# Column sums of wkva as one-column matmuls, the last two pieces of a group taken by key unit, and the first head's key and query units on five and two banks

**Profiler page.** One profiled execution on the slowest core, in us unless ns is written; L12 is line 12 of the kernel. 1 busy time (PEld: TensorE's weight loads), 2 busy tenths in 40 slices (PEclk: granted clock), 3 DMA queues, 4 the chain that ended last, 5 costly groups with the idle time before them and its releaser, 6 DMA issues.

```text
span 2431.9 us, 36182 instructions; the slowest of 8 cores (2428.9 to 2431.9 us)
## 1 busy us (share of the span) xinstructions
PE 2336.1 (96%) x12588; PEld 1063.9 (44%) x12834; DVE 1379.5 (57%) x1628; ACT 1027.5 (42%) x1139; POOL 347.0 (14%) x472
## 2 busy tenths in 40 slices
PE   5799998999999999999999999999999999999996
PEld 2344443444444444444444443444444444444443
DVE  7668663787778777877787776110233334443225
ACT  2462113666666666666666675000222221112003
POOL 2100001222112222222122210000111101111110
PEclk9999999999999999999999999999999999999998
DMA  9954521659698787969786021834677777778765
GB/s 149 170 93 85 98 53 20 83 81 116 93 106 107 91 114 85 117 85 120 98 99 90 10 70 64 181 147 164 194 222 235 199 219 217 225 227 278 230 208 194
DMA packets 88223, 330.66 MB, mean 136 GB/s; under 512 B 48112, under 2 KB 52208, under 8 KB 71152
## 3 DMA queue, kind: packets, MB, share of 16 engines
q0 software_dynamic: 42128, 176.28, 46.3%
q1 hardware_dynamic: 45920, 152.06, 19.0%
HBM read 429.07 MB, written 92.27 MB: 214 GB/s over the span
## 4 chain that ended last, share of the span: by engine, by line
PE 92%; DVE 4%; issue 2%; ACT 1%; DMA 1%; DVEq 0%; POOL 0%; ACTq 0%; POOLq 0%
PE MB L1252 35%; PE Qb L819 11%; PE SL L758 9%; PE PC L841 9%; PE UP L322 7%; PE SL L767 6%; PE KVb L798 5%; PE KVb L805 4%; PE KA L264 4%; DVE wtmp L445 1%; DMA wkva_b<-wkva 1%; PE LG L1277 1%; DVE ot L1479 1%; PE SL L850 1%; PE MB L1263 1%
## 5 line engine op out<-in xcount | busy, mean ns | idle before, releaser
L910 ACT ACTIVATE PT<-SL,negB 128x1024 bf16<-128x1024 f32 x512 | 569.6, 1113 | 343.4 <-PE SL L767 197.9
L1009 DVE TENSOR_TENSOR acc<-acc,PT 128x1024 f32<-128x1024 f32 x416 | 527.4, 1268 | 57.6 <-ACT PT L910 30.2
L1252 PE MATMUL MB<-wp,ln2T 128*128 128x512 bf16 x2004 | 449.7, 379 | 2.3
L1252 PE MATMUL MB<-wp,out_all 128*128 128x512 bf16 x2005 | 440.4, 379 | 2.2
L819 PE MATMUL Qb<-q_cT,wqb 128*128 128x512 bf16 x1062 | 302.1, 382 | 9.0 <-issue 4.6
L758 PE MATMUL SL<-q_nT,k_nT 128*128 128x512 bf16 x1021 | 303.9, 379 | 4.4 <-DVE negB L993 1.6
L1252 PEld LDWEIGHTS MB<-wp,out_all 128*128 128x128 bf16 x2048 | 200.1, 98 | 240.7 <-issue 0.3
L1252 PEld LDWEIGHTS MB<-wp,ln2T 128*128 128x128 bf16 x2048 | 200.0, 98 | 239.9
L841 PE MATMUL PC<-PT,v 128*128 128x512 bf16 x991 | 297.8, 379 | 6.1 <-DVE oc L1016 1.7
L1495 DVE BATCH_NORM_STATS2 stt<-ofh 128x6 f32<-128x512 bf16 x128 | 88.9, 694 | 333.7 <-ACT ofh L1379 326.4
L1379 ACT CAST ofh<-MB 128x512 bf16<-128x512 f32 x64 | 37.4, 585 | 336.5 <-PE MB L1252 333.6
(11 more groups left out here) (167 smaller groups left out, 1888.6 us busy)
## 6 DMA issues: line engine op xcount, KB each, us to landing
wp<-wo_s SPq DMA_DIRECT2D x32, 2048.0 KB, 8.9
wp<-wb_s SPq DMA_DIRECT2D x32, 2048.0 KB, 10.7
wo_s<-wo POOLq DMA_DIRECT2D x16, 2048.0 KB, 24.2
wb_s<-wbt POOLq DMA_DIRECT2D x16, 2048.0 KB, 23.8
wqb<-wqb POOLq DMA_DIRECT2D x16, 1152.0 KB, 18.1
xp<-xb POOLq DMA_DIRECT2D x64, 256.0 KB, 10.1
x_own<-xt POOLq DMA_DIRECT2D x24, 512.0 KB, 25.6
wqa<-wqa POOLq DMA_DIRECT2D x12, 1024.0 KB, 9.0
```

The lines of the kernel that those rows point to most:

```text
L910: s.activation(out=PT[e % NPT], in_=SL[slot_of(r)][:], func=AF.Exp, bias=negB[h % 2], scale=CSCALE).then_inc(s_exp, 1)
L1009: v.tensor_tensor(out=acc_b if r == KT - 1 else acc_f, in0=acc_f, in1=PT[e % NPT], op=ALU.add).then_inc(s_add, 1)
L1252: inst = t.matmul(MB[tt][:], act, WP[wplace(pc)][:, k2, :], start=(k == 0), stop=(k == 31 and st < 2))
```

**Starting point.**

| what | before |
|---|---|
| median of the runs (lowest) | 2433.25 us (2432.83) |
| the profiled execution: its time, its span | 2433.45 us, 2431.9 us |
| TensorE matmuls busy, share of the span | 2336.1 us, 96% |
| VectorE, ScalarE busy | 1379.5 us (57%), 1027.5 us (42%) |
| chain of waits: TensorE, VectorE, issue, ScalarE, DMA | 92%, 4%, 2%, 1%, 1% |
| matmul into UP (L322), 128x512 | 382 ns each |
| one-column matmul into SK (L271) | 163 ns each |
| weight load of 128 columns | 98 ns each |
| TensorE busy in 0 to 20, 20 to 40, 40 to 60, 60 to 80 us | 5.05, 15.48, 13.21, 9.59 us |
| TensorE busy in 360 to 400 us; granted clock | 32.71 us; 0.91 |

**Reference program.**

```python
# x: (4, 2048, 4096)
x = x + _layernorm(_L0_attn_ref(_layernorm(x), ...))
x = x + _layernorm(_L0_ffn_ref(_layernorm(x), ...))

# in the attention block
q_c = rmsnorm(h @ w_qa, g_qa)            # w_qa 4096 x 1536
q   = q_c @ w_qb                         # 32 heads, 128 + 64 columns each
kv  = h @ w_kva                          # w_kva 4096 x (512 + 64)
k_c, k_rope = rmsnorm(kv[..., :512], g_kva), kv[..., 512:]
k_nope, v = split(k_c @ w_kvb)           # 128 + 128 columns a head
out = softmax([q_nope, rope(q_rope)] @ [k_nope, rope(k_rope)].T / sqrt(192)) @ v
return out @ w_o
```

**Change tried.** Three things are changed. The column sums of wkva, which VectorE made by eight reductions and split into two bf16 parts for ten matmuls, are now made by TensorE alone: each block of 128 rows by 128 columns of wkva is loaded as weights and multiplied by one column of ones into SK; in the first group each piece of wkva is now issued ahead of its piece of x. In the other groups the pieces 6 and 7 are taken together, one key unit after the other, and VectorE takes the squares of x of the last piece ahead of the copies out; the first two query units wait for fewer key units. The first norm of the queries is taken before the last query unit is copied out. In the prologue of head 0 the key and value units rotate over five banks (KVP) and the query units over two (QP), in a new order. Tiles and semaphores that are no longer used are removed.

```diff
@@ -264,13 +258,14 @@
         return t.matmul(key_bank(n, j)[:], wkva_b[:, k, key_cols(j)],
                         x_chunk(n, k), start=(k == 0), stop=(k == DK - 1))
 
-    def t_wkva_sums(t):
-        t.wait_ge(s_wsum, 1)
-        for j in range(5):
-            for i in range(2):
-                inst = t.matmul(SK[:, j:j + 1], wcol[i][:, key_cols(j)],
-                                ones128[:, 0:1], start=(i == 0), stop=(i == 1))
-        inst.then_inc(s_wcs, 1)
+    def t_wkva_sums(t, p):
+        for k in range(PK * p, PK * p + PK):
+            for j in range(5):
+                inst = t.matmul(SK[:, j:j + 1], wkva_b[:, k, key_cols(j)],
+                                ones128[:, 0:1], start=(k == 0 and j == 0),
+                                stop=(k == DK - 1 and j == 4), skip_group_check=True)
+        if p == NPC - 1:
+            inst.then_inc(s_wcs, 1)
 
     def t_x_squares(t, n):
         t.wait_ge(s_xtr, NPC * (n + 1))
...
@@ -291,31 +286,35 @@
 
     def t_group(t, n):
         for p in range(NPC):
-            t.wait_ge(s_xin[p], 16 * (n + 1))
             if n == 0:
                 t.wait_ge(s_wkva[p], 16)
+                t_wkva_sums(t, p)
+            t.wait_ge(s_xin[p], 16 * (n + 1))
+            if n >= 1 and p == NPC - 2:
+                continue
+            k0 = PK * p if n == 0 or p < NPC - 1 else PK * p - PK
             if p < NPC - 1:
-                for k in range(PK * p, PK * p + PK):
+                for k in range(k0, PK * p + PK):
                     for j in range(5):
                         t_key_mm(t, n, j, k)
             else:
                 for j in range(5):
-                    for k in range(PK * p, PK * p + PK):
+                    for k in range(k0, PK * p + PK):
                         inst = t_key_mm(t, n, j, k)
                     inst.then_inc(s_kmm, 1)
             if n >= 1 and p == 0:
                 t_x_squares(t, n - 1)
             if n >= 1 and p == 2:
                 t_key_squares(t, n - 1)
-        if n == 0:
-            t_wkva_sums(t)
 
     def t_q_unit(t, n):
         f, c = divmod(n, 2)
         if c == 0:
             t.wait_ge(s_wqa[f % 3], 16 * (f // 3 + 1))
         if n == 0:
-            t.wait_ge(s_kout, 5 * NG)
+            t.wait_ge(s_kout, 5 * NG - 5)
+        if n == 1:
+            t.wait_ge(s_kout, 5 * NG - 4)
         if n >= 2:
             t.wait_ge(s_qraw, n - 1)
         for k in range(DK):
...
@@ -325,9 +324,13 @@
                 t_x_squares(t, NG - 1)
             if k == 7 and n == 1:
                 t_key_squares(t, NG - 1)
+            if k == 19 and n == 2 * QRK - 1:
+                t_q_squares(t, n - 1)
         inst.then_inc(s_qmm, 1)
         if c == 0:
             t.wait_ge(s_qws, f + 1)
+            if n == 0:
+                t.wait_ge(s_kout, 5 * NG)
             t.matmul(CSQ[:, f:f + 1], qcol[f % 2][0], ones128[:, 0:1],
                      start=True, stop=False)
             t.matmul(CSQ[:, f:f + 1], qcol[f % 2][1], ones128[:, 0:1],
...
@@ -345,7 +348,7 @@
             t_group(t, n)
         for n in range(2 * QRK):
             t_q_unit(t, n)
-            if n >= 1:
+            if 1 <= n < 2 * QRK - 1:
                 t_q_squares(t, n - 1)
 
 
...
@@ -428,26 +431,14 @@
         s_x_std(s, NG - 1)
         s.wait_ge(s_const, 32)
         for n in range(2 * QRK):
+            if n == 2 * QRK - 1:
+                s_q_norm(s, 0)
             s_q_out(s, n)
             if n == 0:
                 s_key_norm(s, NG - 1)
             if n == 1:
                 s_key_scale(s, NG - 1)
-        s_q_norm(s, 0)
-
-
-    def v_wkva_sums(v, p):
-        v.wait_ge(s_wkva[p], 16)
-        piece = wkva_b[:, PK * p:PK * p + PK, :].rearrange("p k f -> p f k")
-        if p == 0:
-            then_read(v, v.tensor_reduce(out=wacc, in_=piece, axis=AX.X, op=ALU.add))
-            return
-        then_read(v, v.tensor_reduce(out=wtmp, in_=piece, axis=AX.X, op=ALU.add))
-        then_read(v, v.tensor_tensor(out=wacc, in0=wacc, in1=wtmp, op=ALU.add))
-        if p == NPC - 1:
-            then_read(v, v.tensor_copy(out=wcol[0], in_=wacc))
-            v.tensor_tensor(out=wcol[1], in0=wacc, in1=wcol[0],
-                            op=ALU.subtract).then_inc(s_wsum, 1)
+
 
     def v_wkva_sums_out(v):
         v.wait_ge(s_wcs, 1)
...
@@ -573,9 +564,7 @@
         v.wait_ge(s_vc, 1)
         for n in range(NG):
             for p in range(NPC):
-                if n == 0:
-                    v_wkva_sums(v, p)
-                if p < NPC - 1:
+                if n >= 1 or p < NPC - 1:
                     v_x_squares(v, n, p)
                 if n >= 1 and p == 1:
                     v_x_var(v, n - 1)
...
@@ -587,13 +576,15 @@
             if n == 0:
                 v_wkva_sums_out(v)
             v_mean(v, n)
-            v_key_out(v, n, 0)
-            v_x_squares(v, n, NPC - 1)
-            for j in range(1, 5):
+            for j in range(5):
                 v_key_out(v, n, j)
+            if n == 0:
+                v_x_squares(v, n, NPC - 1)
         v_wqa_sums(v, 0)
         v_x_var(v, NG - 1)
         for n in range(2 * QRK):
+            if n == 2 * QRK - 1:
+                v_q_guard(v, 0)
             v_q_out(v, n)
             if n % 2 == 0 and n // 2 + 1 < QRK:
                 v_wqa_sums(v, n // 2 + 1)
...
@@ -601,7 +592,6 @@
                 v_key_guard(v, NG - 1)
                 v_krope(v, NG - 1)
                 v_key_scale(v, NG - 1)
-        v_q_guard(v, 0)
         v_q_guard(v, 1)
 
 
...
@@ -626,9 +616,9 @@
 
     def g_compress(g):
         for p in range(NPC):
-            g_x_piece(g, 0, p)
             g.dma_start(out=wkva_b[:, PK * p:PK * p + PK, 0:KVR + RD],
                         in_=wkva_d[:, PK * p:PK * p + PK, :]).then_inc(s_wkva[p], 16)
+            g_x_piece(g, 0, p)
         for n in range(1, NG):
             for p in range(NPC):
                 g_x_piece(g, n, p)
...
@@ -851,18 +841,58 @@
                             acc_b[:, c * 512:(c + 1) * 512], start=True, stop=True)
         inst.then_inc(s_sum, 1)
 
+    KVP = [KVb[:], SL[0][:, 512:1024], SL[0][:, 0:512], SL[1][:, 0:512],
+           SL[1][:, 512:1024], KVb[:], SL[1][:, 0:512], KVb[:]]
+    QP = [Qb[:], PC[:, 0:512]]
+
+    def t_first_kv(t, n):
+        if n in (2, 3):
+            t.wait_ge(s_qraw, 2 * QRK - 1)
+        elif n == 4:
+            t.wait_ge(s_qraw, 2 * QRK)
+        elif n >= 5:
+            t.wait_ge(s_kve, (1, 4, 6)[n - 5])
+        for i in range(4):
+            for k in range(KVK):
+                if n < 4 and i == 0:
+                    inst = t.matmul(KVP[n], wkvb_b[0][:, k, 0:ND],
+                                    k_cT[:, k, n * 512:(n + 1) * 512],
+                                    start=(k == 0), stop=(k == KVK - 1))
+                elif n >= 4:
+                    kt = (n - 4) * 4 + i
+                    inst = t.matmul(KVP[n][:, i * 128:(i + 1) * 128],
+                                    k_cT[:, k, kt * 128:(kt + 1) * 128],
+                                    wkvb_b[0][:, k, ND:2 * ND],
+                                    start=(k == 0), stop=(k == KVK - 1))
+        inst.then_inc(s_kvu, 1)
+
+    def t_first_query(t, u):
+        if u == 1:
+            t.wait_ge(s_rq, 1)
+        if u >= 2:
+            t.wait_ge(s_que, u - 1)
+        for k in range(QRK):
+            inst = t.matmul(QP[u % 2], wqb_b[0][:, k, QCOL[u]:QCOL[u] + 128],
+                            q_cT[:, k, u % 2 * 512:(u % 2 + 1) * 512],
+                            start=(k == 0), stop=(k == QRK - 1))
+        inst.then_inc(s_qu, 1)
+
     def t_prologue(t):
         t.wait_ge(s_wkvb[0], 16)
         t.wait_ge(s_kfin, NG)
-        for n in range(8):
-            t_kv_half(t, 0, 2 * n)
-            t_kv_half(t, 0, 2 * n + 1)
-            if n == 0:
+        for n in range(4):
+            t_first_kv(t, n)
+            if n == 2:
                 t_q_squares(t, 2 * QRK - 1)
-                t.wait_ge(s_wqb[0], 16)
-            if n == 1 or n >= 3:
-                u = 0 if n == 1 else n - 2
-                t_query_part(t, 0, u * QRK, (u + 1) * QRK)
+        t.wait_ge(s_wqb[0], 16)
+        for u in range(4):
+            t_first_query(t, u)
+        for n in range(4, 8):
+            t_first_kv(t, n)
+            if n < 6:
+                t_first_query(t, n)
+        t.wait_ge(s_kve, 8)
+        t.wait_ge(s_que, 6)
         t_guard(t, 0)
         t_scores(t, 0, 0)
 
...
@@ -896,7 +926,7 @@
         s.wait_ge(s_kvu, 8 * h + n + 1)
         dst = k_nT[h % 2] if n < 4 else v_sb[h % 2]
         s.copy(out=dst[:, (n % 4) * 512:(n % 4 + 1) * 512],
-               in_=KVb[:]).then_inc(s_kve, 1)
+               in_=KVb[:] if h >= 1 else KVP[n]).then_inc(s_kve, 1)
 
     def s_exps(s, h, r):
         e = 16 * h + r
...
@@ -945,6 +975,7 @@
 
     def v_query_out(v, p, u):
         c = u % 2
+        src = Qb[:] if p >= 1 else QP[c]
         v.wait_ge(s_qu, 6 * p + u + 1)
         if p == 0 and u < 2:
```

(10 more changed lines are left out.)

**Predicted.** TensorE was taken to carry 92% of the chain of waits, with loads limiting the first group. Gains of 14 us in waits before the attention and 7 us in the prologue made 21 us: 2433 - 21 = 2412 us, range 2404 to 2424 us.

**After the run.** New time over old: 0.9894, so faster.

| what | before | after |
|---|---|---|
| median of 20 runs (lowest) | 2432.9 us (2432.14) | 2405.24 us (2403.9) |
| the profiled execution: its time, its span | 2433.45, 2431.9 us | 2404.87, 2403.3 us |
| mean span of the eight cores in the profiled execution | 2430.0 us | 2401.8 us |
| TensorE matmuls busy | 2336.1 us (96%) | 2350.7 us (98%) |
| VectorE busy | 1379.5 us (57%) | 1336.2 us (56%) |

The ratio of the times is 0.9894, with a 95% interval of 0.9879 to 0.991: 27.7 us by the medians, faster, and within 2%.

A forecast was written before the change was run, and what follows sets the result against it.

The forecast's parts named there:

- The loads stay the limit of the first group: First group: TensorE starved by loads, 28.0 us behind those of wkva, and that stays: same bytes at the same pace.
- The sums hide under the loads: First group: the column sums become 160 one-column matmuls on TensorE, which run while x is still landing.
- The strongest way to no gain: First group: one-column matmuls cost 261 ns each, 5.2 us per piece, exceeding the gap by 2.7 us; time 2434 us.
- 15.2 us of waits before the attention, of which 14 come back: TensorE's waits for wcol_lo (3.9 us), kr_t (2.7) and k_cT (5.1 and 3.5); some 14 of 15.2 us expected back.
- The key units are ready sooner, so VectorE empties banks in time: Later groups: last two pieces unit by unit, first unit ready with 32 matmuls still to run; VectorE empties banks meanwhile.
- The prologue, 36.1 to 28.7 us, trimmed to a gain of 7: Head 0, first key unit to first scores: 24.7 us of work plus remaining waits, 7.4 us less, trimmed to 7.
- the 4 us allowed: Prologue of head 0: 1 us of waiting left at the norm and 3 us for the last copies and the guard.
- Attention simply starts earlier: Behind the prologue: attention is bound by TensorE and simply starts earlier, as do its casts.

**Why the prediction came out as it did.**

The measured outcome, 27.7 us less, has three causes of similar size, each taken alone on the kernel before. With only the column sums moved from VectorE to TensorE (and the two loads of a piece swapped) two runs took 2424.9 and 2426.4 us, 6.2 to 7.8 us less; in the profiled one the mean span of the cores was 9.3 us shorter. With only the last pieces taken by key unit and VectorE's copies in one run the kernel took 0.9958 of the time (0.9941 to 0.9974), 10.2 us. With only the prologue on more banks it took 0.9961 (0.9945 to 0.9976), 9.5 us. They add up to what the whole gives but for 1 to 2 us. All three take away time in which TensorE stood and waited or ran at half clock behind a wait, in an otherwise TensorE-bound kernel. The forecast was 21 us, to 2412 us; the time, 2405.2 us, lies in the range, near its lower end. Direction and places were right, and both terms of the sum, 14 us before the attention and 7 us in the prologue, were too small; they measured 19.5 and 10.1 us, and 1.4 us were given back behind them. The range held both misses, which went the same way.

- **The loads stay the limit of the first group: right.** The last piece ended at 68.1 us instead of 68.6 us in the mean of the cores; all but 0.5 us of the gain lies behind it.
- **The sums hide under the loads: right.** Twenty one-column matmuls with their weight loads take 0.5 us from their first to the next key matmul, and for most pieces that falls in the gap in which x is still landing (six of eight on core 4). The strongest way to no gain (load and pass one after the other, 261 ns each, 5.2 us a piece) had the price wrong tenfold. It took the mean lengths of the instructions as the distance between them; the matmuls start some 25 ns apart.
- **15.2 us of waits before the attention, of which 14 come back: mis-sized, 19.5 us by the first key unit of head 0.** (The 14 us were the 15.2 less a trim of 1.2.) Two things were missed. The larger is the clock: TensorE came out of its waits at half clock, 18 matmuls in 7.13 us, and the forecast priced only the standing still. With matmuls that nothing reads put into three of these waits, and all waits kept, the kernel took 2429.4 to 2430.5 us instead of 2433; the same 18 matmuls took 4.8 us up to the next row instead of 7.0, and the granted clock in 80 to 110 us was 1.00 instead of 0.93 to 0.97. The smaller is in the reading of the waits: a matmul row ends when it leaves the pipeline, about 0.16 us after the next one could have started (a row of one matmul is 0.38 us long, and matmuls in a row start 0.22 us apart), so each wait costs that much more than its row says. At a group's end the timeline of the kernel before shows 1.07 + 0.28 + 0.28 = 1.63 us in three waits; from the first squares of x in the second group to those in the third the changed kernel takes 36.26 us instead of 38.38, 2.12 us less, which is 1.63 + 3 x 0.16. Against these stands a wait that the forecast did not see: with TensorE earlier, the first query unit now waits 1.3 us for the sums of wqa.
- **The key units are ready sooner, so VectorE empties banks in time: right in effect, wrong in what does it.** With VectorE's order alone changed and TensorE's matmuls as they were, the kernel already took 0.9964 of the time (0.9949 to 0.9978), 8.8 of the 10.2 us. The squares of x, 1.7 us, had stood between the first and the second copy out of a group. By the start of the fourth group the order alone had won 6.3 us and all of this part 6.6 us, so taking the pieces by key unit gave nothing measurable at the group ends. With the looser waits it gives 2.2 us at the first query unit, of which a new wait takes 1.3 us back.
- **The prologue, 36.1 to 28.7 us, trimmed to a gain of 7: mis-sized, it takes 25.9 us.** The work was added from rows of 2.75 us for a query unit and 1.03 us for a key or value unit; laid end to end they start 2.59 and about 0.87 us apart, so fourteen units are 6 x 2.59 + 8 x 0.87 = 22.5 us and not 24.7. What remained around them was 3.4 us, close to the 4 us allowed. The 36.1 us of before held, beside the waits, 2.3 us of half clock: the four and the twelve matmuls behind the longest wait took 1.87 and 4.18 us instead of 1.03 and 2.75.
- **Attention simply starts earlier: right but for 1.4 us in the mean.** The first scores come 29.6 us and the end 28.2 us earlier. What is lost between is half clock behind the last waits: with twelve matmuls put into the last two waits ahead of the scores, the clock behind them was 1.00 on all cores, the stretch from the first scores to the end took 2022.1 us as in the kernel before, and the three runs took 2401.9 to 2402.5 us, where the changed kernel took 2403.9 to 2406.0.

How much each of the missed terms weighs before the attention is an account, not a run: 15.2 us of waits, some 1.6 us of pipeline in ten waits, 2.5 to 3 us of clock, less 1.3 us of the new wait and 0.2 us of a remaining one make 17.8 to 18.3 us, of 19.5 measured. Of the rest, 0.5 us is the last piece of the first group, which ended that much earlier; 0.7 to 1.2 us stay open, and one profiled execution of each kernel does not tell them from scatter.

**What to carry to other kernels.**

Price a wait of TensorE by three terms, as this case shows them: the idle time in the row, some 0.16 us of pipeline in front of it, and the matmuls at half clock behind it, which the waits view does not show and the granted clock by window does. Add up work by the distance between the starts of rows, never by their lengths. Before rearranging the matmuls, look at what stands between two copies out of PSUM on the engine that frees the banks: 1.7 us of other work there, in each of four groups, held up a TensorE-bound stage, and moving it alone made the kernel 8.8 us faster.

**What the runs showed of the hardware.**

Twenty one-column matmuls, each with its own load of 128 weight columns, cost 0.5 us. The weight loads of the last piece of the first group, and the 20 matmuls behind them, in the changed kernel:

```profile
63.09 0.76 PEld L264 LDWEIGHTS SK<-ones,wkva_b 128*128 128x128 bf16 x20
```

Twenty loads of 97 ns each by the mean take 0.76 us, and the 20 matmuls 0.64 us with a mean of 164 ns: the loads start (0.76 - 0.10) / 19 = 35 ns apart and the matmuls (0.64 - 0.16) / 19 = 25 ns, so both overlap several deep. The Trainium skill, "TensorE: Matmul & The Clock Gate", section "Wait — 56ns, not 53.3ns?", states that start-to-start never falls below about 25 ns however small the matmul is. This trace agrees, with 25 ns between matmuls that have a load of 128 columns each; the loads, 35 ns apart, began 0.22 us ahead of them.

The clock behind a wait is not the same on all cores: with the prologue alone changed, all eight cores ran the same matmuls with the same two waits ahead of the first scores (1.0 and 1.2 us), and in the 12 us from the first scores on seven cores had a granted clock of 1.00 and one had 0.86. That core had the longest span of the eight, 2422.1 us, and the slowest core sets the time.
